# Group statistics of the next sample in the last block, and the head of its q, k, v pipeline in the sample's end

## The diff under test

- Statistics: the last two blocks of the next sample are also loaded into a staging tile (`x_stage`, over the convolution's input) once the last convolution is done; VectorE takes their statistics, and the group norm's chain runs, within the last block. A third meeting of the engines per sample ("arrive" and "all_there" apart) lies at the end of the last block.
- Pipeline: of the steps 0 to 10, the first five (`K1 = 5`) run in the tail of the sample before, between its variance, scaling and output products; for the first sample they run ahead of the loop. After the loop's last sample they run too. The maxima of the first query block all come in steps 5 to 10 (`MAX_IN`). Tiles of the attention stage are moved in the arena so that the two do not overlap.
- Step size: the product of `w_dt` with the sample, summed over three tiles of 128 channels in one PSUM tile before, goes into three groups of 32 rows, one for each tile of channels; the product that turned the result also adds the three (`K_SUM`).
- TensorE's loop over blocks 1 to 5 is written out (`for i in range(1, NB)`).

The diff, cut:

```diff
+        K1 = 5
+        MAX_IN = {5: (0, 1), 6: (2,), 7: (3, 4), 8: (5,), 9: (6,), 10: (7,)}
...
+                sp.wait_ge(s["tap_added"], ONE + len(TAPS) * NB * b + len(TAPS) * NB)
...
                 for i in (NB - 2, NB - 1):
-                    store(sp.snap(b * NB + i), i)
-                    reload(sp.snap(b * NB + i), i, i % 2)
-                meet(sp, b, MEETS - 1)
+                    for m in range(CT):
+                        sp.dma_start(x_stage[:, i - (NB - 2), m, :],
+                                     src[(b + 1) * CT + m, :, bass.ds(i * TB, TB)]).then_inc(s["x_staged"], 16)
+                arrive(sp)
...
+        def prep_pe(pe, b, k):
+
+            if k < NB:
+                xvar_pe(pe, b, k)
+                qkv_pe(pe, b, k)
+            if k + 1 < NB:
+                if k >= K1:
+                    half = (k + 1) % 2
+                    pe.wait_ge(s[f"x_block{half}"], ONE + 16 * CT * (NB // 2) * b)
+                centre_pe(pe, b, k + 1)
+            firsts = MAX_IN.get(k, ())
+            for u in firsts[:1]:
+                first_max_pe(pe, b, u, 0)
+            if 0 <= k - 2 < NB:
+                turn_qk_pe(pe, b, k - 2)
...
             for k in range(CT):
-                mm = nc.tensor.matmul(ps[0:NH, it.bank("d"), :], w_dt[:, k, :], xs_[:, k, bass.ds((it.i + 1) * TB, TB)],
-                                      start=(k == 0), stop=(k == CT - 1))
+                mm = nc.tensor.matmul(ps[PART * k:PART * (k + 1), it.bank("d"), :], w_dt[:, k, :],
+                                      xs_[:, k, bass.ds((it.i + 1) * TB, TB)], start=True, stop=True)
...
+            gn_pe(pe, 0)
+            cen_bias_pe(pe, 0)
+            first_centre_pe(pe, 0)
+            for k in range(K1):
+                prep_pe(pe, 0, k)
             with pe.Fori(0, B) as b:
...
+                pe.wait_ge(s["out_read"], ONE + CT * NB * b)
+                for k in range(K1, NB + 3):
+                    prep_pe(pe, b, k)
+                all_there(pe, MEETS * b)
                 turn_pe(pe, b * NB, b * NB)
...
                 block_pe(pe, b, 0)
-                with pe.Fori(1, NB - 2) as i:
+                b1 = pe.snap(b + 1)
+                for i in range(1, NB):
                     block_pe(pe, b, i)
-                block_pe(pe, b, NB - 2)
-                block_pe(pe, b, NB - 1)
                 G = b * NB + NB
                 it = Items(b, NB)
+                cen_bias_pe(pe, b1)
                 mean_pe(pe, it, G - 1)
-                pe.wait_ge(s["y_read"], ONE + NU * G)
-                variance_pe(pe, G - 1).then_inc(s["extra_mm"], 1)
-                for name in END[1:]:
-                    item_pe(pe, it, G, name)
-                meet(pe, b, 1)
+                all_there(pe, MEETS * b + 2)
+                first_centre_pe(pe, b1)
+                prep_pe(pe, b1, 0)
+                prep_pe(pe, b1, 1)
+                pj_wait(pe, it, "R")
+                variance_pe(pe, G - 1, it.bank("R"), 0).then_inc(s["extra_mm"], 1)
+                prep_pe(pe, b1, 2)
+                spread_root_pe(pe, it, G - 1)
+                prep_pe(pe, b1, 3)
+                out_pe(pe, it, 0)
+                out_pe(pe, it, 1)
+                prep_pe(pe, b1, 4)
+                out_pe(pe, it, 2)
+                arrive(pe)
...
-                for t in range(NT):
+                gn_act(act, 2 * b + 2)
+                arrive(act)
+                all_there(act, MEETS * b + 2)
+                act.wait_ge(s["cen_b_ready"], ONE + b1 + 1)
+                xc_act(act, b1, 0)
+                std_act(act, b1, 0)
+                for t in range(HP):
                     square(act, G - 1, t, G)
+                xc_act(act, b1, 1)
+                for t in range(HP, NT):
+                    square(act, G - 1, t, G)
+                prep_act(act, b1, 1)
                 root(act, G - 1)
                 act.sem_inc(s["zb_ready"], NT)
-                meet(act, b, 1)
+                for k in range(2, K1):
+                    prep_act(act, b1, k)
+                arrive(act)
...
+                all_there(pool, MEETS * b + 2)
...
+                ones_pool(pool, b1)
                 squares_pool(pool, b * NB + NB - 1, 1, NT)
...
+                        if i == NB - 1 and u == NU - 2:
+                            for n in range(CT):
+                                x_stats_dve(dve, b, i - 2, n)
+                            for n in range(2 * CT):
+                                staged_stats_dve(dve, b, NB - 2 + n // CT, n % CT)
+                            dve.wait_ge(s["x_stats"], ONE + CT * NB * b + 2 * CT * NB)
+                            gn_stats_dve(dve, step)
...
                 centre_dve(dve, it, G - 1)
+                all_there(dve, MEETS * b + 2)
+                prep_dve(dve, b1, 0)
+                prep_dve(dve, b1, 1)
                 dve.wait_ge(s["extra_mm"], ONE + 3 * b + 3)
-                var_take(dve, G - 1)
+                var_take(dve, G - 1, it.bank("R"), 0)
                 root_dve(dve, G - 1)
+                prep_dve(dve, b1, 2)
                 for t in range(NT):
                     scale_dve(dve, it, G - 1, t)
-                for t in range(NT):
                     dve.wait_ge(s["y_scaled"], ONE + NT * (G - 1) + t + 1)
...
-                for m in range(CT):
-                    residual(dve, it, G - 1, m)
-                for i in (NB - 2, NB - 1):
-                    for m in range(CT):
-                        x_stats_dve(dve, b, i, m)
-                meet(dve, b, 1)
+                prep_dve(dve, b1, 3)
+                residual(dve, it, G - 1, 0)
+                residual(dve, it, G - 1, 1)
+                prep_dve(dve, b1, 4)
+                residual(dve, it, G - 1, 2)
+                arrive(dve)
```

More of the change, by code:

```diff
@@ L66 @@
 K_M96 = K_EPS + 1
-NK = K_M96 + 1
+K_SUM = K_M96 + 1
+NK = K_SUM + NH
 B_ID, B_BIG, B_SEL = 0, 128, 256
@@ L81, in constants @@
     k[:, K_EPS] = 1e-5
+    for h in range(NH):
+        k[h:CT * PART:PART, K_SUM + h] = 1
     per = C // GROUPS
@@ L188, in program @@
         q_st, k_st = take(L, BF16), take(L, BF16)
-        v_t = shaped(take(32 * 97), 32, 97)
-        w_proj = shaped(take(CT * C), CT, C)
+        rec = take(TB)
+        at[0] = XT_ * (ROWS + 2) * WP
+        negmax = shaped(take(4 * KS), 4, KS)
+        rec_b = take(TB)
         wall_raw = take(P)[0:PD]
         bn_rows = shaped(take(4 * P), 4, P)
+        at[0] = XT_ * (ROWS + 2) * WP + XT_ * TB
+        v_t = shaped(take(32 * 97), 32, 97)
+        at[0] = XT_ * (ROWS + 2) * WP + 2 * XT_ * TB
+        p_sb = shaped(take(4 * TB), 4, TB)
+        cat = shaped(take(CT * TB), CT, TB)
+        proj_y = shaped(take(CT * TB), CT, TB)
+        nm_f, nm_h, nm_m = take(TB), take(TB, BF16), take(TB, BF16)
         xc = shaped(take(2 * TB), 2, TB)
@@ L200, in program @@
         qk_p = shaped(take(2 * NC * 2 * QR, BF16), 2, NC, 2 * QR)
[L201 to L207, removed]
+        w_proj_at = XT_ * (ROWS + 2) * WP + 2 * XT_ * TB + 2 * NT * TB + 4 * HP * CH + 4 * HP * CH + 8 * HP * HD
+        assert at[0] <= w_proj_at
+        at[0] = w_proj_at + 4 * TB + TB + NT * HD + HP * HD + 2 * (P + NS)
+        w_proj = shaped(take(CT * C), CT, C)
         at[0] = 0
+        x_stage = shaped(arena[:, 0:2 * CT * TB], 2, CT, TB)
         pre = shaped(take(XT_ * (ROWS + 2) * WP), XT_, ROWS + 2, WP)
@@ L257, in program, with arrive, all_there, meet @@
         block = ctx.enter_context(nc.Block())
-        MEETS = 2
+        MEETS = 3
+        K1 = 5
+        MAX_IN = {5: (0, 1), 6: (2,), 7: (3, 4), 8: (5,), 9: (6,), 10: (7,)}
         def own(eng):
             eng.sem_inc(s["waited"], 1)
-        def meet(eng, b, n):
+        def arrive(eng):
             own(eng)
             eng.drain().then_inc(s["met"], 1)
-            eng.wait_ge(s["met"], ONE + 5 * (MEETS * b + n + 1))
+        def all_there(eng, meets):
+            eng.wait_ge(s["met"], ONE + 5 * meets)
             own(eng)
+        def meet(eng, b, n):
+            arrive(eng)
+            all_there(eng, MEETS * b + n + 1)
         def begin(eng):
@@ L291, in _ @@
                 sp.dma_start(w_in[:], win[:]).then_inc(s["win_loaded"], 16)
-                for n in range(MEETS - 1):
-                    meet(sp, b, n)
+                all_there(sp, MEETS * b)
+                meet(sp, b, 0)
                 def repeat_c(G):
@@ L327, in _, with gn_sums_pe @@
                     reload(sp.snap(G - 1), i - 1, (i - 1) % 2)
+                sp.wait_ge(s["conv_done"], ONE + VT * NB * b + VT * NB)
+                own(sp)
+                sp.wait_ge(s["tap_added"], ONE + len(TAPS) * NB * b + len(TAPS) * NB)
+                own(sp)
                 for i in (NB - 2, NB - 1):
-                    store(sp.snap(b * NB + i), i)
-                    reload(sp.snap(b * NB + i), i, i % 2)
-                meet(sp, b, MEETS - 1)
+                    for m in range(CT):
+                        sp.dma_start(x_stage[:, i - (NB - 2), m, :],
```

(167 more changed lines are left out.)

54 lines of the change are left out of this document (20 added, 34 removed).

## The program it belongs to

```python
x = x + layer0(gn(x))
x = x + layer1(gn(x))

def layer0(x):                       # single-head attention on 96 of 384 channels
    xn = layernorm(x[:, :96]) * ln_w + ln_b
    q, k, v = bn1(w_qkv @ xn)        # 16, 16 and 96 rows
    out = v @ softmax(q.T @ k / 4).T # 4096 x 4096 scores
    return bn2(w_proj @ relu(concat(out, x[:, 96:])))

def layer1(u):                       # Mamba-2 block
    z, xBC, dt = in_proj(u)          # 768, 896 and 12 rows
    dt = softplus(dt + dt_bias)      # step size of each of 12 heads
    x, Bm, Cm = silu(conv3x3(xBC))
    y = chunk_scan(x, dt, A, Bm, Cm) + D * x
    return out_proj(layernorm(y) * z)
```

## The kernel as it stood

| | |
|---|---|
| median of 3 runs | 5334.0 us (5326.71 to 5335.72) |
| profiled execution, own time | 5327.38 us |
| its span | 5325.6 us |
| TensorE (PE) busy | 4729.2 us, 89% |
| VectorE (DVE) busy | 3338.4 us, 63% |
| ScalarE (ACT) busy | 2960.7 us, 56% |
| GpSimd (POOL) busy | 1813.1 us, 34% |
| chain that ended last | PE 68%, issue 12%, DVE 10%, ACT 6% |
| granted clock 1250 to 1300 us, 1300 to 1350, 1350 to 1400, 1400 to 1450, 1450 to 1500 | 1.00, 0.80, 0.52, 0.80, 1.00 |

### Profiler output for the unedited kernel

How to read it: one execution, slowest core, us unless ns; L and a number is a source line. 1 busy time by engine, 2 the same in 40 slices (tenths; PEclk the granted TensorE clock), 3 DMA queues, 4 the chain that set the end, 5 groups by cost and what they waited for, 6 DMA issues and landing times.

```text
span 5325.6 us, 76502 instructions
## 1 busy us (share of the span) xinstructions
PE 4729.2 (89%) x20322; PEld 2297.3 (43%) x20322; DVE 3338.4 (63%) x5932; ACT 2960.7 (56%) x5262; POOL 1813.1 (34%) x2328
## 2 busy tenths in 40 slices
PE   5999789998799979999879987999987998799997
PEld 3333444444433344444443334444444333444443
DVE  4554678784455367878445536787844553788884
ACT  2444577774344457777434445777733443676773
POOL 2000355564200035556420013555532001355553
PEclk9999789999799978999979997999997999799998
DMA  2000000000000000000000000000000000000000
GB/s 89 0 0 0 3 17 14 28 14 27 37 0 0 0 3 17 14 28 15 27 37 0 0 0 3 17 14 28 15 30 33 0 0 0 5 15 18 23 21 32
DMA packets 35588, 82.80 MB, mean 16 GB/s; under 512 B 4641, under 2 KB 4865, under 8 KB 34305
## 3 DMA queue, kind: packets, MB, share of 16 engines
q1 hardware_dynamic: 35328, 79.91, 4.4%
HBM read 46.34 MB, written 25.17 MB: 13 GB/s over the span
## 4 chain that ended last, share of the span: by engine, by line
PE 68%; issue 12%; DVE 10%; ACT 6%; POOL 2%; DMA 1%; DVEq 0%; ACTq 0%; SPq 0%; POOLq 0%
PE ps L460 16%; PE ps L623 10%; PE ps L610 9%; PE ps L433 5%; PE ps L545 5%; PE ps L444 4%; PE ps L407 3%; PE ps L699 2%; PE ps L704 2%; DVE ps L1566 2%; PE ps L673 1%; POOL arena L1301 1%; PE ps L683 1%; DVE arena L1661 1%; PE ps L717 1%
## 5 line engine op out<-in xcount | busy, mean ns | idle before, releaser
L460 PE MATMUL ps<-arena 128*97 128x512 f32 x2048 | 1058.3, 600 | 45.1 <-ACT arena L1142 45.1
L1142 ACT ACTIVATE arena<-ps 128x512 f32<-128x512 f32 x1024 | 603.5, 596 | 833.7 <-PE ps L444 831.4
L1566 DVE SCALAR_TENSOR_TENSOR ps<-arena,vec,ps 128x512 f32<-128x512 f32 x1344 | 915.1, 746 | 60.0 <-ACT ps L1048 55.7
L1497 DVE TENSOR_REDUCE maxes<-ps 128x1 f32<-128x512 f32 x896 | 591.8, 686 | 441.5 <-PE ps L407 437.7
L1415 POOL TENSOR_TENSOR x_sample<-x_sample,arena 128x512 f32 x96 | 121.6, 1267 | 1658.3 <-ACT arena L1133 1658.3
L545 PE MATMUL ps<-x_sample,w_in 128*128 (+2 forms) x1344 | 631.6, 608 | 7.4 <-ACT arena L1034 7.4
L623 PE MATMUL ps<-arena,w_out 128*128 128x512 f32 x1152 | 521.7, 604 | 20.9 <-DVE arena L1906 20.9
L610 PE MATMUL ps<-x_sample,w_in 128*128 (+1 forms) x1152 | 526.6, 597 | 0.0
L1301 POOL TENSOR_TENSOR arena<-arena 128x384 f32<-128x384 f32 x256 | 281.8, 1101 | 700.7 <-ACT arena L866 700.7
L460 PEld LDWEIGHTS ps<-arena 128*97 128x97 f32 x2048 | 326.6, 165 | 368.2 <-ACT arena L1142 166.7
L1238 POOL TENSOR_TENSOR arena<-arena 128x512 f32<-128x512 f32 x256 | 331.8, 1296 | 424.1 <-ACT arena L1061 421.7
(11 more groups left out here) (203 smaller groups left out, 7522.9 us busy)
## 6 DMA issues: line engine op xcount, KB each, us to landing
out<-x_sample SPq DMA_DIRECT2D x96, 256.0 KB, 2.0
x_sample<-x SPq DMA_DIRECT2D x96, 256.0 KB, 3.1
w_in<-win SPq DMA_DIRECT2D x4, 2496.0 KB, 11.0
arena<-arena SPq DMA_DIRECT2D x64, 128.0 KB, 2.4
x_sample<-x SPq DMA_DIRECT2D x3, 2048.0 KB, 12.1
arena<-wproj SPq DMA_DIRECT2D x4, 576.0 KB, 4.6
w_out<-wout SPq DMA_DIRECT2D x1, 1152.0 KB, 18.7
kf<-consts SPq DMA_DIRECT2D x1, 619.0 KB, 17.1
```

Source lines behind the costliest of these rows:

```text
L460: mm = nc.tensor.matmul(ps[0:97, bass.ds(out_bank(qb), 1), :].rearrange("p a n -> p (a n)"), v_t[:, st - 1, :], p_sb[:, (st - 1) % 4, :], ...
L1142: nc.scalar.activation(p_sb[:, st % 4, :], ps[:, st % 2, :], ACT.Exp, scale=QK ** -0.5).then_inc(s["exps"], 1)
L1497: V.tensor_reduce(maxes[:, n // NB, n % NB:n % NB + 1], ps[:, 2 + n % 2, :], AX.X, ALU.max)\
L1566: ins = V.scalar_tensor_tensor(shaped(acc[:, t, :], ROWS, W) if last else bank, pre[:, t, dy:dy + ROWS, dx:dx + W], vec[:, V_CW + 9 * t + ...
```

## Measured

About level: a run takes 0.49% less time than it did.

The changed kernel takes 5304.4 us (median of 6 runs, 5299.4 to 5307.6) where the kernel before took 5330.4 us (5320.5 to 5335.7) in the same comparison: a ratio of 0.9951 with a 95% interval of 0.994 to 0.9962. It is faster, by 26 us or 0.5%, where a gain of 125 us was forecast.

The account below looks back on a forecast made before the run. A serial chain through several engines was taken to bound the turn between samples, TensorE the blocks before it. From 5334 us, minus 114 (three turns), plus 16 (first sample, last end), minus 27 (product): 5209 us, range 5165 to 5255 us.

Parts of the forecast that it names:

- The statistics come off the path, because they come from a staged copy in the last block: Turn between samples: store, reload, statistics and group norm, 19.1 us, leave the serial path; no price for the last block.
- The first five pipeline steps, moved into the tail's waits, lengthen it by 10 us: Sample's tail: pipeline steps 0 to 4, 36.5 us in the open before, were estimated to add 10 us there.
- its strongest way to a slower kernel: In-order queues delay variance, root and scaling: tail +45 us, turn gains only 4 us, products nothing; about 5373 us; slower 0.04.
- The last six pipeline steps take about 30 us: End of the turn: steps 5 to 10, 23.0 us before, lengthen to about 30 us with eight more maxima.
- the 19.1 us that were to come off the path: Second part of the old turn: store, reload, statistics and group norm, to be removed from the serial path.
- The step-size product in three column groups saves 0.9 us in each of 32 blocks: Every block: overlapping column groups cut the product from 2.7 to 1.8 us; 29 us at most, 27 us counted.
- The first sample costs 6 us: Ahead of the first sample's attention: its maxima come later, adding 6 us.

## Looking back

### Why the prediction was wrong

The direction was right and the size was not: 5209 us was forecast, in a range from 5165 to 5255 us, and 5304 us were measured. The main cause is that the moved work lengthened the stretches it went to: the last block by 9.1 us, to which the forecast gave no price, and the tail by 15.5 us, to which it gave 10 us. With the work in both stretches in another order the kernel took 5248.2 us.

**What made the kernel faster** is what the prediction named. The next sample's statistics, store, reload and group norm, and five steps of its q, k, v pipeline, no longer stand in the open between two samples: the stretch from the last residual to the last first maximum fell from 78.7 to 38.5 us at the first turn, and by 119.6 us over the three turns. The interleaving is needed for it: with the five steps put behind the tail they took 34.4 us there, and the kernel 5378.6 us in the one run.

**What took most of it back** is the growth of the last block from 87.0 to 96.1 us and of the tail from 37.4 to 52.9 us, four times each, 98 us in all. About half of that is the order of the work in the queues of TensorE and VectorE (56 us by the times of the kernel with both orders mended); the rest is the work itself, of which the prediction had priced 40 us, for the tail alone.

1. *The statistics come off the path, because they come from a staged copy in the last block*: this step failed. The prediction looked at the turn alone and put the last block's price at nothing, without a reason. There VectorE took nine statistics ahead of the last two gates that the output product needs. TensorE waited 3.4 us for them, and after the wait ran most of that product at half clock, 8.22 us instead of 5.4 us. Four last blocks cost 36.4 us. With the same statistics one unit later in VectorE's queue, the block fell to 89.6 us and the kernel to 5276.2 us (ratio to the kernel before 0.9895 instead of 0.9951); 2.6 us per block stayed.

2. *The first five pipeline steps, moved into the tail's waits, lengthen it by 10 us*: a term that was mis-sized; it measured 15.5 us, at four ends 62 us. The 10 us were an estimate without a working. The root's spread stood behind the third of the five steps and started 20.6 us after the centring, not 12.8 us. A gating stood behind each scaling, so the first output product started 10.8 us behind the spread, not 7.3 us. The remaining 4.2 us came behind that start, where the fifth step stands between the output products. With the spread ahead of the third step and the scalings ahead of the gatings the tail took 45.6 us and the kernel 5275.0 us (the two edits were not run apart). That tail is 8.2 us longer than before the change, so the 10 us were about right for this order. The prediction did name this mechanism, in-order queues, as its strongest way to a slower kernel, but with 45 us for the tail and a chance of 0.04 for any slower kernel, and not with a smaller size in the sum.

3. *The last six pipeline steps take about 30 us*: mis-sized as well. From the last residual to the clearing behind the maxima it is 38.5 us. TensorE's branch back to the loop's start takes 3.4 us there, in which it does nothing. The kernel before had a stop of 3.1 us in its chain as well, on VectorE, between the statistics and their aggregation: the 19.1 us that were to come off the path held a stop that only moved to another engine. Then the first two of the six steps run at half clock: the stretch's mean granted clock is 0.69. The Trainium skill's page "Runtime: NRT & Kernel Launch", in the section on instruction fetch mechanics, says that a taken branch to a target outside the fetched pages stalls until they are loaded. The trace agrees as far as it goes: the branch instruction itself lasted 3.4 us in the median; what it waited for the trace does not tell.

4. *The step-size product in three column groups saves 0.9 us in each of 32 blocks*: this step failed in its second half. The product gained more than forecast, 2.74 to 1.06 us, because its column groups overlap. The Trainium skill's page "TensorEngine Tiling (Array Packing)", under its key properties, says that tiles of the array operate independently; the trace agrees, with six instructions of 0.6 us in 1.06 us. But a middle block gained 0.2 us. TensorE lost part of the lead in a wait for ScalarE (0.4 us) and in a turning product that takes 1.06 instead of 0.41 us. A stretch of 3.4 us at half clock cost another 1.5 us, and most of that came back because a later wait of 1.07 us for VectorE is gone. Whether the clock or VectorE holds the block there isn't shown. With the product put back alone the kernel took 5297.5 us, ratio 0.9948 (0.9927 to 0.9968), against 0.9951 (0.994 to 0.9962) with it: no difference. By the traces that hides two parts: 8.9 us lost in blocks 1 to 6 of the four samples, and 15 us won in the last blocks, where the first output product then ran at full clock. What the product would give if the clock held was not tried.

5. *The first sample costs 6 us*: it cost 12.5 us. Its maxima come later, and the fifth step, which ran at full clock beside maxima before (0.83 us for the variance's matmuls), now runs without them and at half clock (1.87 us), and so does the sixth.

Points 1 and 2 are the main cause of the missing gain, and they are separate: with both orders mended the kernel took 5248.2 us, ratio 0.9847 (0.9831 to 0.9864), inside the range that was forecast, near its upper end. Of the 95 us between forecast and measurement that is 56 us. What is left lies, by the traces, in the last six steps (24 us more than forecast over three turns), the product (14 us), what the statistics still cost in four last blocks (11 us) and the first sample (6.5 us).

### What to carry to other kernels

Work that is moved off a serial stretch lands in the queue of an engine that looks half idle (VectorE was busy 38.7 of 87.0 us in that block), and it costs whatever the next instruction in that queue is holding up: price the stretch it goes to, by asking which wait ends first behind the new place. Between the links of a serial chain put the chain's next link first and the filling work behind it; here that alone was worth 7.3 us per tail. And a faster product is worth what the rest of the block lets through, not its own time: here a middle block gained 0.2 us of 1.7.

### What the runs showed of the hardware

TensorE's granted clock can fall at a place where its own instructions are unchanged. In the changed kernel it was 0.50 for 3.4 us in blocks 2 to 5 of every sample, behind a wait of 1.31 us for VectorE. With the product put back it was 1.00 at this place of all these blocks, behind the same wait, and in the kernel before in all but one, behind 1.30 us. After the wait of 3.36 us in the last block the output product took 8.22 us, mostly at half clock, in the changed kernel, and after nearly the same wait (3.35 us) 5.39 us at full clock with the product put back. So the length of the wait just before doesn't decide it alone; what does isn't shown, and each kernel has one trace. A gain of 1.7 us in TensorE's time is therefore no gain until the granted clock of the rows behind it has been read too.

A branch at the end of a long loop body isn't free: TensorE's lasted 3.4 us in the median, and it lay in the open once nothing else filled that time.
